# Test-time-training rows sent from tile to tile on chip through two row buffers, with the scan written out

## What was changed

A group's rows go straight from `rows_out` to `rows`, in 16 transfers of 16 partitions each, and `rows_dram` is gone. `rows_out` becomes two buffers, so that group n waits for the transfers of group n-2. Each group's transfers have a semaphore of their own. The upper half of `rows` is zeroed by GpSimd in place of ScalarE. The scan of VectorE and of ScalarE is written out like TensorE's.

```diff
--- before.py
+++ after.py
@@ -622,7 +622,7 @@
         cos = sb("cos", [P, SEQ // P * DK, DH0])
         sin = sb("sin", [P, SEQ // P * DK, DH0])
         crossed = sb("crossed", [P, GT * DK, P])
-        rows_out = sb("rows_out", [P, GT * DK, 2, P])
+        rows_out = [sb(f"rows_out{i}", [P, GT * DK, 2, P]) for i in range(2)]
         keys = sb("keys", [P, DK, TOKENS])
         rows = sb("rows", [P, STEPS0, 2 * P])
         unit = sb("unit", [P, PAIR])
@@ -633,7 +633,6 @@
         w_o = sb("w_o", [P, DK, D])
         gamma = sb("gamma", [P, DK])
         beta = sb("beta", [P, DK])
-        rows_dram = nc.dram_tensor("rows_dram", [TOKENS, 2 * D], F32).ap()
         z_dram = nc.dram_tensor("z_dram", [TOKENS, D], F32).ap()
         norm_z = Norm(core, ctx, "tout", lambda n: sem(f"out_{n}"), z, scale=gamma, shift=beta, keep_xt=False)
 
@@ -647,8 +646,7 @@
         values_mm = sem("values_mm")
         values_out = sem("values_out")
         rows_zeroed = sem("rows_zeroed")
-        rows_stored = sem("rows_stored")
-        rows_in = sem("rows_in")
+        rows_in = [sem(f"rows_in{n}") for n in range(GROUPS)]
         start_mm = sem("start_mm")
         z_mm = [sem(f"z_mm{b}") for b in range(BATCH)]
         z_kept = [sem(f"z_kept{b}") for b in range(BATCH)]
@@ -676,19 +674,16 @@
             for dst, src in ((mask, "pair_mask"), (unit, "pair_unit"), (w_o, "ttt_o"), (gamma, "ttt_gamma"),
                              (beta, "ttt_beta")):
                 sp.dma_start(dst[:], io[src]).then_inc(out_weights_in, 16)
-            by_tile = rows_dram.rearrange("(t p) m -> p t m", p=P)
-            by_step = rows_dram.rearrange("(b t s) (h m) -> b h s t m", b=BATCH, s=MB, h=DK)
             sp.wait_ge(rows_zeroed, 1)
             for n in range(GROUPS):
-                g = ORDER[n]
                 sp.wait_ge(values_out, n + 1)
                 sp.wait_ge(keys_rotated, n + 1)
-                sp.dma_start(by_tile[:, GT * g:GT * g + GT, :],
-                             rows_out[:, :, :, :].rearrange("p (j h) c m -> p j (h c m)", h=DK)).then_inc(rows_stored, 16)
-                sp.wait_ge(rows_stored, 16 * n + 16)
-                b, steps = n % 2, slice(HALF * (n // 2), HALF * (n // 2 + 1))
-                for h in range(DK):
-                    sp.dma_start(rows[of_step(b, h), steps, :], by_step[b, h][:, steps, :]).then_inc(rows_in, 16)
+                b, at = n % 2, HALF * (n // 2)
+                for t in range(PER_PART):
+                    for h in range(DK):
+                        sp.dma_start(rows[of_step(b, h), at + t:at + HALF:PER_PART, :],
+                                     rows_out[n % 2][MB * t:MB * (t + 1), h::DK, :, :].rearrange("s j c m -> s j (c m)")
+                                     ).then_inc(rows_in[n], 16)
             z_by_step = z_dram.rearrange("(b t s) (h m) -> b h s t m", b=BATCH, s=MB, h=DK)
             z_by_tile = z_dram.rearrange("(b t p) d -> t p b d", b=BATCH, p=P)
             for part in range(PARTS):
@@ -722,7 +717,8 @@
                     pe.wait_ge(keys_done, n)
                 for h in range(DK):
                     for j in range(GT):
-                        last = pe.transpose(B[2 + h][:, j * P:(j + 1) * P], rows_out[:, DK * j + h, 0, :], core.ident[:, :])
+                        last = pe.transpose(B[2 + h][:, j * P:(j + 1) * P], rows_out[n % 2][:, DK * j + h, 0, :],
+                                            core.ident[:, :])
                 last.then_inc(keys_turned, 1)
 
             def step(t):
@@ -731,15 +727,15 @@
                     pe.wait_ge(z_kept[b], t + 1)
                     for h in range(DK):
                         for q in range(QUADS):
-                            last = pe.matmul(B[4 + q][of_step(b, h), 0:PAIR],
-                                             keys[quad(q), h, MB * t + SEQ * b:MB * (t + 1) + SEQ * b],
+                            last = pe.matmul(B[4 + q][of_step(b, h), 0:PAIR], keys[quad(q), h, MB * t + SEQ * b:MB * (t + 1) + SEQ * b],
                                              state[quad(q), DK * b + h, :], start=True, stop=True)
                     last.then_inc(z_mm[b], 1)
                 for b in range(BATCH):
                     pe.wait_ge(error_done[b], t + 1)
                     for h in range(DK):
                         for q in range(QUADS):
-                            last = pe.matmul(B[DK * b + h][quad(q), 0:PAIR], rows[of_step(b, h), t, PAIR * q:PAIR * (q + 1)],
+                            last = pe.matmul(B[DK * b + h][quad(q), 0:PAIR],
+                                             rows[of_step(b, h), t, PAIR * q:PAIR * (q + 1)],
                                              error[of_step(b, h), q, :], start=False, stop=True, skip_group_check=True)
                     last.then_inc(change_mm[b], 1)
 
@@ -765,10 +761,10 @@
             for q in range(NBG):
                 last = pe.matmul(B[q][:, 0:PAIR], core.ident[:, :], unit[:, :], start=True, stop=True)
             last.then_inc(start_mm, 1)
-            pe.wait_ge(rows_in, 16 * DK * GROUPS // 2)
             for t in range(STEPS0):
-                if t == HALF:
-                    pe.wait_ge(rows_in, 16 * DK * GROUPS)
+                if t % HALF == 0:
+                    for n in range(BATCH):
+                        pe.wait_ge(rows_in[2 * (t // HALF) + n], 16 * DK * PER_PART)
                 step(t)
             for b in range(BATCH):
                 pe.wait_ge(z_kept[b], STEPS0 + 1)
@@ -783,10 +779,10 @@
                 if n + 1 < GROUPS:
                     norm.scalar_std(act, n + 1)
                 act.wait_ge(values_mm, n + 1)
-                if n:
-                    act.wait_ge(rows_stored, 16 * n)
+                if n >= 2:
+                    act.wait_ge(rows_in[n - 2], 16 * DK * PER_PART)
                 for q in range(2):
-                    last = act.activation(rows_out[:, 4 * q:4 * q + 4, 1, :],
+                    last = act.activation(rows_out[n % 2][:, 4 * q:4 * q + 4, 1, :],
                                           B[4 + q][:, :].rearrange("p (g m) -> p g m", m=P), ACT.Copy, scale=STEP_SCALE)
                 last.then_inc(values_out, 1)
                 if n + 1 < GROUPS:
@@ -799,14 +795,13 @@
             def step(t):
                 for b in range(BATCH):
                     act.wait_ge(error_done[b], t + 1)
-                    act.copy(by_quad(rows[upper(b), bass.ds(t, 1), P:]), z_banks[upper(b), :, :]).then_inc(z_kept[b], 1)
+                    act.copy(by_quad(rows[upper(b), t:t + 1, P:]), z_banks[upper(b), :, :]).then_inc(z_kept[b], 1)
 
             norm.scalar_std(act, 0)
             norm.scalar_copies(act, 0)
-            act.copy(rows[:, :, P:], core.zero[:, 0:1, 0:P].to_broadcast([P, STEPS0, P])).then_inc(rows_zeroed, 1)
             for n in range(GROUPS):
                 project(n)
-            with act.Fori(0, STEPS0) as t:
+            for t in range(STEPS0):
                 step(t)
             act.wait_ge(out_weights_in, 80)
             norm_z.scalar_std(act, 0)
@@ -814,6 +809,10 @@
             for n in range(GROUPS - 1):
                 norm_z.scalar_std(act, n + 1)
                 norm_z.scalar_copies(act, n + 1, [(out_mm, n + 1)])
+
+        @block.gpsimd
+        def _(pool):
+            pool.memset(rows[:, :, P:], 0.0).then_inc(rows_zeroed, 1)
 
         @block.vector
         def _(dve):
@@ -825,17 +824,18 @@
                 head = slice(0, DH0)
                 low, high = slice(0, DH0 // 2), slice(DH0 // 2, DH0)
                 read = by_head(core.low[:, 0:2 * GW].rearrange("p (g m) -> p g m", m=P))
-                across, turned = by_head(crossed[:, :, :]), by_head(rows_out[:, :, 0, :])
+                across, turned = by_head(crossed[:, :, :]), by_head(rows_out[n % 2][:, :, 0, :])
                 dve.wait_ge(keys_mm, n + 1)
+                if n >= 2:
+                    dve.wait_ge(rows_in[n - 2], 16 * DK * PER_PART)
                 if n:
-                    dve.wait_ge(rows_stored, 16 * n)
                     dve.wait_ge(keys_turned, n)
                     dve.wait_ge(keys_rotated, n)
                 dve.tensor_tensor(turned, read, wide(cos, head), ALU.mult)
                 dve.tensor_tensor(across[:, :, :, low], read[:, :, :, high], wide(sin, low), ALU.mult)
                 dve.tensor_tensor(across[:, :, :, high], read[:, :, :, low], wide(sin, high), ALU.mult).then_inc(products, 1)
                 dve.wait_ge(products, n + 1)
-                dve.tensor_tensor(rows_out[:, :, 0, :], rows_out[:, :, 0, :], crossed[:, :, :], ALU.add
+                dve.tensor_tensor(rows_out[n % 2][:, :, 0, :], rows_out[n % 2][:, :, 0, :], crossed[:, :, :], ALU.add
                                   ).then_inc(keys_rotated, 1)
 
             def new_state(b):
@@ -847,7 +847,7 @@
                 for b in range(BATCH):
                     dve.wait_ge(z_mm[b], t + 1)
                     dve.scalar_tensor_tensor(error[upper(b), :, :], z_banks[upper(b), :, :], -STEP_SCALE,
```

(11 more changed lines are left out.)

## What the kernel has to compute

```python
k = (x @ Wk.T) ...; v = (x @ Wv.T) ...        # by head, Dh = 16
k = k * cos + _rotate_half(k) * sin
W0 = eye(Dh)
def step(W, kv):
    kc, vc = kv                               # 16 tokens of one head
    z = einsum('bhsd,bhde->bhse', kc, W)
    grad = einsum('bhsd,bhse->bhde', kc, (z - vc) * inv_n)
    return (W - LR * grad, z)
_, zs = lax.scan(step, W0, (k_c, v_c))
out = layernorm(zs) * ln_gamma + ln_beta
return out @ Wo.T
```

## Baseline

| | us |
|---|---|
| median of three runs | 2791.19 (2788.41 to 2795.38) |
| the profiled execution, and its span | 2788.46, 2786.7 |
| first instruction of the stage on VectorE | 163.01 |
| first and last error of the scan on VectorE start | 225.4, 358.9 |
| VectorE's first instruction on the scan's output starts | 365.83 |

### Its profile

The page is one execution under the profiler, slowest core; times in us unless marked ns, Lnnn a source line. Parts: engine busy times, 40 slices in busy tenths (PEclk is TensorE's granted clock), DMA queues, the critical chain, the costliest instruction groups (busy, mean ns, idle before and its releaser), DMA issues. The chain is left out here.

```text
span 2786.7 us, 53361 instructions
## 1 busy us (share of the span) xinstructions
PE 2368.0 (85%) x17192; PEld 2042.4 (73%) x17192; DVE 1886.8 (68%) x3680; ACT 1591.5 (57%) x3017; POOL 1305.3 (47%) x1188
## 2 busy tenths in 40 slices
PE   6976659867699997379999999999999774999994
PEld 5864447744699997368888887888788542999994
DVE  5543546454588886658886885888588562788885
ACT  4332224243588886157775775777477351788884
POOL 0000000057488887055553553555355076578885
PEclk9985569977799998689999999999999887999997
DMA  8435100042688886192000000000000022787886
GB/s 316 183 72 82 38 13 1 17 116 102 168 208 203 208 205 150 58 343 100 0 1 1 0 0 1 0 0 1 1 0 0 19 94 90 206 209 202 203 206 170
DMA packets 197043, 277.90 MB, mean 100 GB/s; under 512 B 51456, under 2 KB 137280, under 8 KB 196800
## 3 DMA queue, kind: packets, MB, share of 16 engines
q1 hardware_dynamic: 132416, 225.37, 26.4%
q0 software_dynamic: 64512, 50.96, 9.5%
HBM read 157.42 MB, written 143.79 MB: 108 GB/s over the span
## 5 line engine op out<-in xcount | busy, mean ns | idle before, releaser
L2106 DVE TENSOR_REDUCE att_bias<-low 128x1 f32<-128x1024 f32 x256 | 312.2, 1219 | 182.2 <-PE low L1892 182.1
L2033 ACT CAST att_turned_hi<-high 128x512 fp32r<-128x512 f32 x512 | 275.3, 589 | 255.6 <-PE high L1902 248.0
L1378 POOL DMA_INDIRECT moe_a_sum<-moe_a_e_y,moe_a_e_row x192 | 308.9, 1609 | 84.4 <-issue 63.9
L1378 POOL DMA_INDIRECT moe_b_sum<-moe_b_e_y,moe_b_e_row x192 | 305.2, 1589 | 90.1 <-issue 67.5
L2147 DVE TENSOR_TENSOR att_turned_lo<-high,att_turned_hi 128x512 fp32r<-128x512 f32 x512 | 327.1, 680 | 1.7 <-ACT att_turned_hi L2033 1.7
L2076 POOL TENSOR_TENSOR att_raw<-att_raw,att_cos 128x512 f32<-128x512 f32 x64 | 82.0, 1281 | 485.3 <-ACT att_raw L2008 485.3
L2012 ACT ACTIVATE att_probs<-low,att_bias 128x1024 f32<-128x1024 f32 x256 | 288.7, 1128 | 15.8 <-DVE att_bias L2106 15.7
L1902 PE MATMUL high<-ident,att_probs 128*128 128x128 f32 x2048 | 267.2, 274 | 0.1
L1902 PEld LDWEIGHTS high<-ident,att_probs 128*128 128x128 f32 x2048 | 237.3, 141 | 38.2 <-issue 2.8
L1913 PE MATMUL high<-att_turned_hi,mla_latent 128*128 128x512 f32 x512 | 217.4, 425 | 1.1 <-DVE att_turned_lo L2147 1.1
L1892 PE MATMUL low<-mla_keys_hi,att_query_hi 128*128 128x512 f32 x512 | 207.1, 405 | 10.1 <-POOL att_query_lo L2080 5.3
(11 more groups left out here) (442 smaller groups left out, 6834.4 us busy)
## 6 DMA issues: line engine op xcount, KB each, us to landing
slots_x<-zero SPq DMA_DIRECT2D x128, 390.0 KB, 5.1
moe_a_e_x<-slots_x SPq DMA_DIRECT2D x64, 390.0 KB, 4.2
moe_b_e_x<-slots_x SPq DMA_DIRECT2D x64, 390.0 KB, 4.6
moe_a_e_w<-in_l_gate_up SPq DMA_DIRECT2D x64, 368.0 KB
moe_b_e_w<-in_l_gate_up SPq DMA_DIRECT2D x64, 368.0 KB
moe_a_e_rows<-in_l_down SPq DMA_DIRECT2D x64, 128.0 KB
moe_b_e_rows<-in_l_down SPq DMA_DIRECT2D x64, 128.0 KB
moe_a_e_rows<-in_l_down SPq DMA_DIRECT2D x128, 48.0 KB
```

The costliest lines, as they stand in the source:

```text
L1378: pool.indirect_dma_start(out=core.sums[name][par], out_offset=bass.IndirectOffsetOnAxis(ap=row[par][:, j:j + 1], axis=0), in_=y[par][:, j ...
L2033: act.copy(turned_hi[par][:, 4 * q:4 * q + 4, j * P:(j + 1) * P], B[4 + q][:, :].rearrange("p (c k) -> p c k", k=P)).then_inc(hi_done[q], 1)
L2106: dve.tensor_reduce(bias[:, j % 2:j % 2 + 1], core.scores[j % 2][:, :], AX, ALU.max, negate=True).then_inc(bias_done, 1)
```

## Expected

The prediction took the chain of four token groups through one row buffer, waiting on DRAM stores, to set the stage's end. Gains of 12.7 + 5 - 3 + 3, about 18 us, gave 2773 us, range 2764 to 2783.

## Timing with the edit

Run time went down by 0.75%.

The kernel takes 2769.89 us, median of three runs (2768.88 to 2773.81), against 2791.19 before: a ratio of 0.9925 (95% interval 0.990 to 0.995). The profiled execution has a span of 2768.1 us, against 2786.7.

What follows compares the result with a forecast made beforehand.

Steps and rivals of the forecast that it cites:

- The wait of the groups for the buffer: Before the scan: with two buffers, groups no longer wait for the store, last rotation 16.6 us after the second, saving 12.7 us.
- The zero fill moved to GpSimd: Before the scan: the 7.03 us fill leaves ScalarE, where it sat between first group and second's standard deviation; 5 us gain.
- The transfers' price: Before the scan: sixteen 64 KB transfers per group replace one store and two fetches, estimated at 9 to 13 us per group.
- 3 us given back by the last group: Before the scan: transfers slower than the 8.3 us pace may make the fourth group wait for the second's; 3 us lost.
- The written-out loops: In the scan: VectorE's loop overhead goes, 0.05 us gained a step, 3 us over 64 steps; nothing for ScalarE.
- TensorE's code and work stay.: In the scan: TensorE's code and work are unchanged; no gain or loss was counted for them.
- The risk named: Before the scan: 16-to-16-partition transfers at half the fetch's rate, 20 us or more per group; time about 2795 us.

## Looking back

### Why the prediction was right in its time and wrong in several of its terms

The main cause of the gain: the rows of the scan no longer come in large transfers that hold up TensorE's code, and with two buffers the groups no longer wait for each other ahead of the scan. The first was worth 9.6 us of the scan (133.14 to 123.58 us with the loops as before); the written-out loops add 2.6 to 2.7 us. The second buffer made the scan start 9.8 us earlier when it was the only change, more than the 8.1 us that the whole change gained there, since the move of the zero fill took 1.5 us back. So the way on chip is not shown to be needed for either part: over DRAM, two buffers had the early start, and fetches in small pieces had most of the scan's gain (125.50 us). The two together were not run.

- **The time.** 2773 us was forecast in a range of 2764 to 2783, and 2769.89 measured. That the sum was close is luck: about 15 us were expected ahead of the scan and 3 in it, and 8.1 and 12.2 came. One term had the wrong sign, two were too large, and the largest gain in the scan was missing.

- **The wait of the groups for the buffer, 12.7 us expected to go.** The mechanism was right and the size was a little off. With two buffers alone, rows still over DRAM, the scan began 9.8 us earlier. The pace taken for free-running groups, 8.3 us, was read between the key rotations of two groups of which the first had been late; unhindered rotations come 9.32 us apart (181.47, 190.79), with TensorE's products as the one wait. The second to the last rotation went from 29.27 to 19.14 us, so 10.1 us went there, and 1.0 us came back between the first two. Another 1.1 us, not in the forecast, went between the last rotation and the scan's first error (9.27 to 8.20 us), where TensorE's granted clock was 0.74 on the mean before and 0.99 after.

- **The zero fill moved to GpSimd, 5 us expected as gain.** This step failed: the first rotation came 2.1 us later, counted from the stage's start. On ScalarE the fill ran for 7.03 us while TensorE's first products took until about 176.8 us, so it had held the first rotation, at 178.58, back by some 2 us only. On GpSimd it ran for 6.92 us at the very start and stopped VectorE's first scalings, which took 5.59 us in place of 1.38. With the fill put back on ScalarE in the new kernel they took 1.38 us, and the scan began 1.5 us earlier. By the Trainium skill, SBUF — State Buffer, section "SBUF: two separate sides", VectorE in a mode that uses two ports and GpSimd share one pair of ports as an exclusive lock, and the one that comes second is fully blocked. The trace agrees with that: the fill began first, the first of the four scalings ran 4.63 us and ended 0.15 us after the fill, and the other three took 0.40 us each. Which mode the scalings ran in, the trace does not tell.

- **The transfers' price, 9 to 13 us per group, and 3 us given back by the last group.** The price came out at the top of that or a little above: 16 issues took 11.2 us (44.82 us for 64) and one landed in 2.6 us; from a group's first issue to its last landing it took 12.5 to 14.3 us, for the three groups whose landings the trace has. The give-back was smaller than 3 us: the trace names the transfers for a wait of 6.14 us before the last rotation at 209.93, but TensorE's products for that group ended only at about 209.4, so the transfers cost some 0.5 us.

- **The written-out loops, 3 us expected.** Right in the sum: 2.6 us with the loops written out in the old kernel, 2.7 us between the new kernel with and without loops. But 0.05 us had been taken for every step. Steps with no wait for code went from 1.64 to 1.53 us; the other half, which wait for code, stayed near 2.3 us, so half the steps kept the gain and half did not.

- **"TensorE's code and work stay."** This step hid the largest miss. The code stayed, but the traffic that its loading competes with did not. Before, one early step took 10.71 us, because TensorE stopped for 8.80 us in the middle of 32 products; two 512 KB fetches kept the 16 transfer engines over nine tenths busy until about 240.5 us, no packet of instructions moved between 231.4 and 240, and the next one moved from 240.40, as the fetches drained. That was 8.94 us after TensorE had gone on from its wait for the packet before. In the first half of the scan, over the eight kernels traced, the other packets from the second on started 1.0 to 1.9 us after that point, but for two: 9.00 us with the loops alone written out and 6.25 us with two buffers over DRAM, both under large fetches too. With only those fetches cut into 64 KB pieces the wait at that place was 0.31 us and the scan fell from 133.14 to 125.50 us. With two buffers and large fetches there were two such waits, 8.73 and 6.05 us, and the scan took 138.76 us. The last group's store of 1 MB seems to do the same on a smaller scale, though it was not changed by itself: the third step took 3.4 to 3.6 us in the three kernels where its code came as that store drained, and 2.1 to 2.4 us in the four that had no store. By the Trainium skill, Advanced Engine Details and Errata, section "ISA Cache", code is held in lines of 16 KB, 256 instructions each; the traces agree on the size, with 32 packets of 16 KB for 64 steps of 64 products and 64 weight loads.

- **The risk named, transfers from 16 partitions to 16 at half the rate.** It didn't come: 2.6 us to land. But with one buffer the same transfers, 17 us from group to group, made the kernel slightly slower than before: 2797.45 us against 2791.42.

What stays open: whether the size of a piece or the spacing of its issues lets the code through, and where in the transfer engines the packet was held. Why the wait outlasted the fetches by some 3 us (240.5 to 243.8) is only in part open: the packet itself took 1.84 us, and the products went on 1.56 us after it, as they do behind most packets of code in these traces (1.2 to 1.6 us).

### What to carry to other kernels

Here a long stop of an engine in the middle of straight code (8.80 us), put down to "issue", with an instruction packet that came only when a large transfer ended, was a wait for code. Where a trace shows the same, try first to cut or space the transfers that lie under the written-out stretch. Starting such a stretch earlier, over the same large transfers, can give the gain back, as two buffers over DRAM did (9.8 us gained ahead of the scan, 5.6 us lost in it). And before work is moved to an idle engine, ask what it overlapped with where it was: the 7 us fill had cost about 2 us on ScalarE, and on GpSimd it cost 1.5 us more.

### What the runs showed of the hardware that was not expected

- With two 512 KB fetches in flight TensorE waited 8.80 us for a 16 KB packet of code; with sixteen 64 KB fetches of the same bytes the wait there was 0.31 us.
- TensorE went on 1.2 to 1.6 us after the end of most such packets, which took about 1 us each (median) in the scan.
- A 6.92 us memset on GpSimd stopped VectorE's scalings (5.59 us for four, 1.38 without it), but not the statistics just before: the four BATCH_NORM_STATS2 ran in 1.40 us under the same memset, as they did in the kernel before without it.
- A shorter step did not shorten the written-out scan in proportion: 0.11 us less in a step without a wait for code gave 2.7 us over 64 steps, not 7, since the steps with a code load stayed as long.
